# Splitting the mixed weights of a per-sample convolution two pieces per epoch in four epochs, in place of one per epoch in eight

### Which function is being tuned?

```python
def reference(x, weight, att_w, att_b):            # x (16, 256, 56, 56) f32, weight (4, 256, 256, 3, 3)
    v = _gn(x)                                     # group norm, 32 groups
    pooled = mean(v, axis=(2, 3))
    att = sigmoid(pooled @ att_w.T + att_b)        # (16, 4): one factor per sample and kernel
    agg_w = einsum('nk,kocij->nocij', att, weight) # one mixed weight per sample
    return x + conv3x3(v[n], agg_w[n]) for each n  # padding 1
```

### What was edited?

Pieces 0 and 4, 1 and 5, 2 and 6, 3 and 7 are split in epochs 0, 1, 2 and 3; before, one piece was split in each of the epochs 1 to 8. The wait of the mix for the low parts moves from its beginning into `mix_tile`: tile 0 waits for those of the first input half, tile 4 (the first that reads the second half) for all. The first low part is made ahead of the attention of the next sample, the second behind it. The first epoch's lists are put in another order on PE, DVE and ACT: the units of the next mix come one group earlier or so, and the two splits are put in.

```diff
-MAXED = [1, 0]
-SPLIT = ((), (0,), (4,), (1,), (5,), (2,), (6,), (3,), (7,))
+MAXED = [0, 1]
+SPLIT = ((0, 4), (1, 5), (2, 6), (3, 7))
...
             def mix_tile(n, m):
...
+                if not is_first(n) and m in (0, FULL):
+                    new = [i for i in split_in(n - 1) if m == FULL or i < JT]
+                    if new:
+                        pe.wait_ge(w_lo, len(split_before(n - 1)) + len(new))
...
             def mix(n, u):
                 if u == 0:
                     pe.wait_ge(att_ready, n + 1)
-                    if split_in(n - 1):
-                        pe.wait_ge(w_lo, len(split_before(n)))
...
             # PE, first epoch
+            logits_mm(1)
             group(0, 5, 0)
             group(0, 5, 1)
             group(0, 6, 0)
-            logits_mm(1)
             group(0, 6, 1)
+            mix(1, 0)
             group(0, 7, 0)
             group(0, 7, 1)
+            mix(1, 1)
             group(0, 8, 0)
-            mix(1, 0)
             group(0, 8, 1)
-            mix(1, 1)
+            mix(1, 2)
             group(0, 9, 0)
             group(0, 9, 1)
-            mix(1, 2)
...
             # DVE, later epochs
                 add_rows(n, b, 3, 0)
-                v_low(n, 1, 4)
-                if more:
-                    attention(n + 1)
-                add_rows(n, b, 3, 1)
                 if len(split_in(n)) > 0:
                     w_low(n, 0)
+                v_low(n, 1, 4)
+                if more:
+                    attention(n + 1)
+                if len(split_in(n)) > 1:
+                    w_low(n, 1)
+                add_rows(n, b, 3, 1)
...
             # DVE, first epoch, up to the first group's operands
             norm_too(0, 0, 1, 1)
-            norm_too(0, 0, 1, 0)
-            v_pair(0, 0, 0, 3)
+            w_max(0)
             attention(0)
+            norm_too(0, 0, 1, 0)
+            w_max(1)
+            v_pair(0, 0, 0, 3)
             v_pair(0, 0, 0, 1)
             v_low(0, 0, 3)
             v_low(0, 0, 4)
-            w_max(1)
-            v_single(0, 0, 0, 5)
-            w_max(0)
+            u_pair(0, 0, 1)
             v_low(0, 0, 1)
-            u_pair(0, 0, 1)
+            v_low(0, 0, 2)
             w_bound()
-            v_low(0, 0, 2)
             w_scale()
-            v_low(0, 0, 5)
             unscales()
             u_pair(0, 1, 1)
             u_low(0, 0, 2)
+            u_low(0, 1, 1)
             u_low(0, 0, 1)
+            u_pair(0, 1, 3)
             u_low(0, 1, 2)
-            u_low(0, 1, 1)
             u_pair(0, 0, 3)
...
+            attention(1)
+            w_low(0, 0)
+            v_low(0, 1, 3)
             v_single(0, 0, 1, 5)
             take_edge(0, 0, 5, 0)
+            w_low(0, 1)
...
             # ACT, later epochs
                 v_high(n, 1, 0)
+                if len(split_in(n)) > 1:
+                    w_high(n, 1)
...
             # ACT, first epoch
             w_sum(2, 0)
+            norm(0, 0, 0, 0)
             w_sum(3, 1)
+            w_sum(4, 2)
...
-            u_high(0, 0, 0)
-            u_high(0, 0, 1)
             u_high(0, 0, 2)
-            u_high(0, 0, 5)
-            u_high(0, 1, 2)
             u_high(0, 1, 1)
+            u_high(0, 0, 1)
+            u_high(0, 1, 2)
...
+            w_aside_too(0)
+            exponential(1)
+            norm(1, 1, 1, 0)
+            w_high(0, 0)
             v_high(0, 1, 3)
             v_high(0, 1, 4)
+            w_high(0, 1)
```

More of the change, by code:

```diff
@@ L78 @@
 V_LO_FIRST = [
-    (0, 3), (0, 4), (0, 1), (0, 2), (0, 5), (0, 0), (1, 1), (1, 2),
-    (1, 3), (1, 5), (1, 4), (1, 0),
+    (0, 3), (0, 4), (0, 1), (0, 2), (0, 0), (0, 5), (1, 1), (1, 2),
+    (1, 3), (1, 4), (1, 5), (1, 0),
 ]
@@ L87 @@
 U_LO_FIRST = [
-    (0, 2), (0, 1), (1, 2), (1, 1), (0, 3), (1, 3), (0, 0), (0, 4),
-    (1, 0), (1, 4), (1, 5), (0, 5),
+    (0, 2), (1, 1), (0, 1), (1, 2), (1, 3), (0, 3), (1, 4), (0, 4),
+    (0, 0), (1, 0), (0, 5), (1, 5),
 ]
@@ L97 @@
 V_HI_FIRST = [
-    (0, 3), (0, 4), (0, 1), (0, 2), (0, 5), (0, 0), (1, 1), (1, 2),
+    (0, 3), (0, 4), (0, 2), (0, 1), (0, 0), (1, 2), (0, 5), (1, 1),
     (1, 3), (1, 4), (1, 5), (1, 0),
@@ L106 @@
 U_HI_FIRST = [
-    (0, 0), (0, 1), (0, 2), (0, 5), (1, 2), (1, 1), (1, 0), (0, 3),
-    (1, 3), (0, 4), (1, 4), (1, 5),
+    (0, 2), (1, 1), (0, 1), (1, 2), (1, 3), (1, 4), (0, 3), (0, 4),
+    (1, 0), (0, 0), (1, 5), (0, 5),
 ]
@@ L826, in epoch @@
                 add_rows(n, b, 3, 0)
+                if len(split_in(n)) > 0:
+                    w_low(n, 0)
                 v_low(n, 1, 4)
@@ L829, in epoch @@
                     attention(n + 1)
+                if len(split_in(n)) > 1:
+                    w_low(n, 1)
                 add_rows(n, b, 3, 1)
-                if len(split_in(n)) > 0:
-                    w_low(n, 0)
                 if more:
@@ L941, in _ @@
             u_low(0, 0, 2)
+            u_low(0, 1, 1)
             u_low(0, 0, 1)
+            u_pair(0, 1, 3)
             u_low(0, 1, 2)
-            u_low(0, 1, 1)
             u_pair(0, 0, 3)
-            u_pair(0, 1, 3)
+            u_low(0, 1, 3)
             u_low(0, 0, 3)
-            u_low(0, 1, 3)
-            v_single(0, 0, 0, 0)
-            u_low(0, 0, 0)
+            u_low(0, 1, 4)
             u_low(0, 0, 4)
             v_pair(0, 0, 1, 1)
+            v_single(0, 0, 0, 5)
+            u_low(0, 0, 0)
+            v_single(0, 0, 0, 0)
+            channel_stats(1)
             v_low(0, 0, 0)
+            group_shift(1)
             u_low(0, 1, 0)
             take_other(0, 2, 0)
[L956 to L960, removed]
             take_other(0, 3, 0)
             take_other(0, 2, 1)
-            v_single(0, 0, 1, 0)
[L964 to L969, removed]
+            v_low(0, 0, 5)
+            u_low(0, 0, 5)
+            group_variance(1)
+            u_low(0, 1, 5)
+            v_low(0, 1, 1)
+            norm_scale(1)
+            take_edge(0, 0, 4, 0)
+            take_other(0, 3, 1)
+            take_edge(0, 0, 4, 1)
+            v_low(0, 1, 2)
+            v_pair(0, 0, 1, 3)
+            v_single(0, 0, 1, 0)
+            attention(1)
+            w_low(0, 0)
+            v_low(0, 1, 3)
             v_single(0, 0, 1, 5)
-            v_low(0, 1, 3)
-            take_edge(0, 0, 4, 1)
-            norm_scale(1)
             take_edge(0, 0, 5, 0)
+            w_low(0, 1)
             take_edge(0, 0, 5, 1)
+            v_low(0, 1, 4)
+            v_pair(1, 1, 0, 1)
             add_rows(0, 0, 3, 0)
+            add_rows(0, 0, 3, 1)
             v_low(0, 1, 5)
-            v_low(0, 1, 4)
-            attention(1)
             v_low(0, 1, 0)
-            add_rows(0, 0, 3, 1)
-            v_pair(1, 1, 0, 1)
             v_pair(1, 1, 0, 3)
@@ L986, in _ @@
             v_low(1, 0, 2)
+            u_pair(1, 0, 1)
+            u_low(1, 0, 1)
+            u_low(1, 0, 2)
             take_other(0, 8, 0)
-            u_pair(1, 0, 1)
             take_other(0, 9, 0)
-            u_low(1, 0, 1)
             add_rows(0, 0, 9, 0)
+            take_other(0, 8, 1)
             v_low(1, 0, 4)
-            take_other(0, 8, 1)
-            u_low(1, 0, 2)
             u_pair(1, 1, 1)
+            take_other(0, 9, 1)
             u_pair(1, 1, 3)
-            take_other(0, 9, 1)
             u_low(1, 1, 1)
@@ L1003, in _ @@
             u_pair(1, 0, 3)
+            u_low(1, 1, 3)
             add_rows(0, 0, 9, 1)
-            u_low(1, 1, 3)
             u_low(1, 0, 3)
+            u_low(1, 1, 4)
             take_edge(0, 0, 11, 1)
-            u_low(1, 1, 4)
             v_single(1, 1, 0, 0)
@@ L1212, in _ @@
             norm(0, 0, 0, 1)
-            norm(0, 0, 0, 0)
             bias()
@@ L1216, in _ @@
             w_sum(2, 0)
+            norm(0, 0, 0, 0)
             w_sum(3, 1)
+            w_sum(4, 2)
+            take_taps(0, 0)
+            take_taps(0, 1)
             v_high(0, 0, 3)
-            take_taps(0, 0)
             v_high(0, 0, 4)
-            take_taps(0, 1)
-            v_high(0, 0, 1)
-            w_sum(5, 2)
             take_taps(0, 2)
             take_taps(0, 3)
-            w_sum(4, 3)
+            w_sum(6, 3)
+            v_high(0, 0, 2)
+            take_taps(0, 4)
+            v_high(0, 0, 1)
@@ L1227, in _ @@
             w_sum(7, 4)
-            take_taps(0, 4)
-            w_sum(6, 5)
-            v_high(0, 0, 2)
             take_taps(0, 5)
-            v_high(0, 0, 5)
             take_taps(0, 6)
+            w_sum(5, 5)
             take_taps(0, 7)
             take_taps(0, 8)
-            u_high(0, 0, 0)
-            u_high(0, 0, 1)
-            u_high(0, 0, 2)
-            u_high(0, 0, 5)
-            u_high(0, 1, 2)
-            u_high(0, 1, 1)
-            u_high(0, 1, 0)
-            sums(1, 1, 0, 0)
@@ L1244, in _ @@
[L1244 to L1253, removed]
-            v_high(0, 1, 1)
[L1255 to L1260, removed]
@@ L1261, in _ @@
-            sums(1, 1, 1, 1)
-            take_pair(0, 0, 3, 1)
```

(60 more changed lines are left out.)

### Where does the old version spend its time?

One profiled execution on the slowest core, in us unless ns is written; L12 is line 12 of the kernel. 1 busy time (PEld: TensorE's weight loads), 2 busy tenths in 40 slices (PEclk: granted clock), 3 DMA queues, 4 the chain that ended last, 5 costly groups with the idle time before them and its releaser, 6 DMA issues.

```text
span 1335.7 us, 22954 instructions
## 1 busy us (share of the span) xinstructions
PE 1287.5 (96%) x8596; PEld 731.8 (55%) x8596; DVE 1209.1 (91%) x2121; ACT 916.6 (69%) x1441; POOL 56.8 (4%) x72
## 2 busy tenths in 40 slices
PE   1899999999999999999999999999999999999998
PEld 0455555555555555555555555555555555555555
DVE  7988999999999999999999998999989999998983
ACT  4875767867667676676867767677776767667531
POOL 0000000000000000000000000000000000000000
PEclk9899999999999999999999999999999999999999
DMA  9214644446543555534455452555525255552434
GB/s 381 99 22 125 180 115 104 129 130 176 143 107 108 137 157 145 144 89 133 141 145 156 98 145 77 149 139 145 145 54 153 84 146 145 128 154 60 98 98 142
DMA packets 30475, 174.59 MB, mean 131 GB/s; under 512 B 3488, under 2 KB 3744, under 8 KB 28320
## 3 DMA queue, kind: packets, MB, share of 16 engines
q1 hardware_dynamic: 20288, 113.94, 23.1%
q0 software_dynamic: 8928, 49.78, 22.2%
q10 hardware_dynamic: 1152, 9.44, 2.2%
HBM read 112.33 MB, written 51.38 MB: 123 GB/s over the span
## 4 chain that ended last, share of the span: by engine, by line
PE 95%; issue 4%; DVE 1%; POOL 0%; POOLq 0%; DVEq 0%
PE pM L480 86%; PE pG L442 4%; PE pG L433 4%; PE pS L415 0%; DVE Us L655 0%; DVE E L642 0%; POOL small L1321 0%; DVE Vs L660 0%; DVE T L636 0%; POOL sel L1317 0%; DVE X L767 0%; DVE small L901 0%; DVE small L890 0%; DVE small L889 0%; DVE small L891 0%
## 5 line engine op out<-in xcount | busy, mean ns | idle before, releaser
L480 PE MATMUL pM<-Vs,Us 128*128 128x385 f16 (+1 forms) x6912 | 1160.2, 330 | 2.6 <-DVE Us L655 2.6
L480 PEld LDWEIGHTS pM<-Vs,Us 128*128 128x128 f16 x6912 | 673.5, 98 | 495.7 <-issue 23.2
L1026 ACT CAST Vs<-E 128x784 f16<-128x784 f32 x192 | 159.8, 840 | 137.3 <-DVE E L628 72.2
L603 DVE SCALAR_TENSOR_TENSOR T<-X 128x392 f32<-128x392 f32 x384 | 193.4, 560 | 12.2 <-ACT X L1081 10.5
L660 DVE TENSOR_TENSOR Vs<-E,Vs 128x784 f16<-128x784 f32 x192 | 182.9, 969 | 4.0 <-ACT Vs L1026 4.0
L628 DVE SCALAR_TENSOR_TENSOR E<-T 128x784 f32<-128x784 f32 x128 | 119.1, 972 | 2.2
L1041 ACT ACTIVATE Us<-E 128x768 f16<-128x768 f32 x120 | 95.9, 835 | 35.6 <-DVE E L642 35.6
L642 DVE SCALAR_TENSOR_TENSOR E<-G,T 128x768 f32<-128x768 f32 x128 | 117.0, 955 | 2.2
L1101 ACT ACTIVATE unused<-X,small 128x784 bf16<-128x784 f32 x120 | 113.8, 949 | 3.9
L1062 ACT ACTIVATE X<-pM,small 128x392 f32<-128x392 f32 x128 | 74.6, 583 | 59.3 <-PE pM L480 59.2
L655 DVE SCALAR_TENSOR_TENSOR Us<-E,Us 128x768 f16<-128x768 f32 x120 | 111.8, 952 | 0.1
(11 more groups left out here) (83 smaller groups left out, 646.9 us busy)
## 6 DMA issues: line engine op xcount, KB each, us to landing
X<-x_dram SPq DMA_DIRECT2D x66, 784.0 KB, 5.4
out_dram<-X SPq DMA_DIRECT2D x64, 784.0 KB, 3.8
X<-x_dram POOLq DMA_DIRECT2D x62, 784.0 KB, 8.1
W<-w_dram SPq DMA_DIRECT2D x8, 1152.0 KB, 19.7
G<-W ACTq DMA_DIRECT2D x8, 1152.0 KB, 5.6
attw<-attw_dram SPq DMA_DIRECT2D x1, 128.0 KB, 8.3
small<-attb_dram SPq DMA_DIRECT2D x1, 0.5 KB, 8.9
```

Of the source, the lines that this page charges most:

```text
L480: mm = pe.matmul(tile_rows(bank(k, o))[:, :, first:last], Us[:, j, a, c, o, kx, :], v_in(j, b, c, kx), start=(at < 2 and i == 0), stop=(i ...
L603: ins = dve.scalar_tensor_tensor(out=dst[c], in0=a[c], scalar=scale, in1=d[c], op0=ALU.mult, op1=ALU.add)
L1026: act.copy(v_out(j, 0), e_buf(n, ("V", chunk, j))).then_inc(v_hi, 1)
```

### What were the times without the change?

| | |
|---|---|
| time, median of 3 runs | 1337.74 us (1337.7 to 1338.12) |
| the profiled execution: time, span | 1337.87 us, 1335.7 us |
| PE busy | 1287.5 us, 96% of the span |
| DVE busy | 1209.1 us, 91% |
| ACT busy | 916.6 us, 69% |
| chain that ended last | PE 95%, issue 4%, DVE 1% |
| PE idle ahead of f32 mix matmuls (L433), no releaser shown | 8.1 us |
| PE idle ahead of f16 mix matmuls (L442), no releaser shown | 2.4 us |
| `w_low` on DVE (L907) | 8 of 2.61 us, first at 182.0 us, last at 754.6 us |
| first convolution matmul | 52.7 us |

### What was expected?

TensorE, busy 96% of the span, was taken to set the end. From 1337.7 us, 8.6 for the mix, 9 for the wait and 1 for the first group came off and 2 of waits were added: about 1321 us, range 1315 to 1328.

### What happened to the run time?

Faster: a run takes 1.1% less time than it did.

The changed kernel takes 1322.72 us (median of 4 runs, 1321.95 to 1323.59) beside 1337.88 us before: a ratio of 0.9885, 95% interval 0.9871 to 0.9899. That is 15.2 us less, in the predicted range and 1.7 us above the predicted 1321 us. The span of the profiled execution falls by 15.9 us, from 1335.7 to 1319.8.

What follows compares the result with a forecast made beforehand.

Steps and rivals of the forecast that it cites:

- The mix: TensorE's weight mix: with all eight pieces split earlier, four mixes save about 1.9 us and the fifth 0.95, together 8.6 us.
- The wait: TensorE's idle time ahead of the mixes for low parts: of 10.5 us, 1.5 us stay for the attention, saving 9 us.
- The first epoch: Start of the kernel: first group about 1 us earlier, against about 2 us of waits for the logits and the attention.
- the first group about 1 us earlier: TensorE's first convolution group: needs three low parts of U where it needed four, so starts about 1 us earlier.
- The waits in the first epoch: TensorE in the first epoch: VectorE nearly full, two splits more, waits of about 2 us for the logits and the attention.
- The way to the other side: First four epochs: VectorE has no room, eight splits (20.9 us) stand before TensorE; about 1340 us; chance of slower 0.04.

### Why was the prediction right, and where it was off?

The main cause of the 15.2 us is two savings on TensorE, which sets the end in every later epoch. The mix of the weights is short from the fifth sample on and not from the tenth (8.8 us). And TensorE hardly stands at the mixes for low parts any more (of 10.5 us there 0.7 are left, for the attention): five epochs have nothing to split, and in the others the low part that the first tiles read is ready in time, while the other one is waited for only where it is read.

- **The mix, forecast at 8.6 us: right.** The forecast said that one unsplit piece keeps a tile of the mix long, since the four column strips run beside each other, so only the last piece of an input half counts. The changed kernel's mix took 8.33 us with four pieces split, 8.29 with six and 6.38 with all eight, and the five mixes that got short earlier saved 8.6 us, the three before them 0.14. With one piece left in f32 to the end, every later mix took 7.34 us and the kernel 1333.47 us, 10.8 us more; an eighth of the saving per piece would have made 3 us. The Trainium skill's page "TensorE: Matmul & The Clock Gate", in "Part 3: Packing small matmuls — row/col tiling", states that matmuls at different tile positions overlap and that a pack spans about the duration of one of them. The trace agrees: 8.29 us with six of eight pieces at the cheaper form, beside 8.39 us with none.
- **The wait, forecast at 9 us saved: right in kind, 0.8 us too small.** The forecast read the 1.36 us ahead of each mix as a stop for the low part of the newly split piece. Moving only TensorE's wait in the kernel before, to the tiles that read the part, took 5.2 us off (1332.71 us): four epochs lost the stop, and four, whose tile 0 reads the part, kept it. Putting the wait back in the changed kernel made it 1339.92 us, slower than before, since the second low part ends 2.5 us or more behind the point where the mix can begin. The forecast left 1.5 us of waits for the attention in three epochs; 0.36 us in each of two were left.
- **The first epoch, forecast at 1 us lost in all: the step that failed is "the first group about 1 us earlier".** It came 0.9 us later (53.60 beside 52.70 us). The forecast counted the low parts of U that VectorE makes for it, three in place of four, and that saving came (2.88 beside 3.80 us). What it left out stands ahead of them. VectorE's bound of the weights waits 1.41 us for ScalarE's last sum over a piece, and the scales that U needs come 1.2 us later (47.23 beside 46.04 us). Then ScalarE works off 4.1 us of sums over the next sample before it makes the first high part of U, at 49.63 us, and VectorE stands 0.6 us for it. With these sums moved behind the high parts the group came 5.7 us after the scales, in place of 6.4; but the second slot then waited 4.70 us, and the kernel took 1326.46 us. With ScalarE's last sum over a piece moved ahead of two other items the bound came 0.74 us earlier, but the group still came late (54.15 us) and the kernel took 1322.96 us, because ScalarE's list stood between.
- **The waits in the first epoch, forecast at 2 us for the logits and the attention: the size was near, the place wrong.** 1.2 us were lost there, 0.5 for low parts of U at the second slot and 0.7 for the taking of results around the mix; neither the logits nor the attention held TensorE. A further 0.5 us wait stands at 384 us; the profile names no releaser for it.
- **The way to the other side** was that VectorE has no room for two low parts an epoch, so that all eight stand before TensorE. VectorE had room: with the wait in its new place TensorE's remaining waits between 55 and 1270 us are 2.4 us. That this danger was real all the same is shown by the wait put back: with it, the same schedule of splits gives nothing (1339.92 us).

Sum of the measured terms: -8.8 for the mix, -9.8 for the wait, +0.9 for the first group, +1.2 and +0.5 for the new waits: -16.0 us, beside -15.9 us of span. The mix and the wait saved 1.0 us more than forecast, the first group and the new waits cost 1.6 us more; that these misses nearly cancel is luck. The new first epoch itself buys nothing that can be measured: with its old lists and the splits in epochs 1 to 4 the kernel took 1321.99 us beside 1322.72, in overlapping ranges. It makes one mix more short, 2.0 us, and gives this back: the second slot starts 1.6 us later (61.85 beside 60.23 us), and the waits behind it are 0.4 us longer.

### What carries over to other kernels?

When the strips of a tile run beside each other at two speeds, as in this mix, the slow one sets the time of the tile: convert whole tiles, as early as the engine that converts has room, and expect next to nothing from a piece that is not the last of its tile. Put a wait at the instruction that reads the data and not at the head of the block; here two splits in one epoch paid only then. In a starting phase count the ready time of a group on every engine's list in order, not on the one engine that makes the last operand, and count the second group too.

### What did the runs show of the hardware?

The clock after a stop was not a matter of the stop's length alone. In the kernel before, stops of 1.36 us left the granted clock at 1.00. With the wait put back in the changed kernel, stops of 5.40, 2.92 and 2.65 us were followed by 0.50, 0.51 and 0.58, near the lower of the two levels (1.2 of 2.4 GHz), and f32 mix matmuls took 1.06 us in place of 0.59; but a stop of 2.90 us was followed by 1.00. The first convolution slot behaves alike: after 2.57 us of idle it ran at 0.51 between 54 and 56 us in the kernel before, after 2.47 us at 1.00 with the old first epoch and the later splits, and after 2.86 us at 1.00 with ScalarE's sums moved.

The clock of the first slot did not set the start of the second. In the changed kernel, with the first slot at 0.50 and 0.79 between 54 and 58 us, the second slot began 8.25 us after the first group (53.60 to 61.85 us), and with the bound taken earlier, with the first slot at 1.00, also 8.25 us (54.15 to 62.40): in both it waited for low parts of U from VectorE, 0.53 and 2.11 us.
